# One load queue at the opening, 64x64 quarters of the array in local attention, and a new order of the work

### What is the reference?

```python
# x, ctx: (64, 64, 128); per batch row, 16 heads of 64
x = x + tanh(g_xattn) * xattn(ctx, layernorm(x), mask)
# xattn: both inputs layer-normed with weights, keys and values from both, masked softmax, @ Wout + bout
y = layernorm(x)
for l in range(2):                                          # the gated block, two layers
    h = shift_token(y)                 # second half of the channels moved one token on
    q, k, v = split(h @ wqkv[l])       # 8 heads of 64
    q, k = rotary(l2norm(q) * qs, l2norm(k) * ks)
    y = y + local_attention(q, k, v) @ wo[l]                # one causal window of 64 tokens
    h = (layernorm(shift_token(y)) * lg[l] + lb[l]) @ w1[l] + b1[l]
    a, g = split(h)                    # 341 each
    y = y + (a * gelu(g)) @ w2[l] + b2[l]
out = x + tanh(g_ffn) * y
```

### What does the change do?

- The query and key weights of the opening, two parts of 256 KB each, loaded by two queues, become three parts each (2, 2 and 4 of the eight head pairs), all in SyncE's queue and behind the first half of the tokens; the second half of the tokens comes before the last part.
- The qk products are grouped so that the two row halves of the array alternate and write to different banks; the statistics of four token groups are taken in one step instead of two of two; the warm-up before the first product goes from 13 to 21 products, with 2 and 3 more between the parts.
- The local scores of a tile are one call in which row halves and column halves of the array alternate over all four 64x64 quarters; the mixing likewise, with its result in another order of heads, which `wo` is reordered for on the host. The MLP's shift is four 64x64 products instead of two 128x64.
- `TURN` and `BANK` are new throughout: the last turn is 2686 instead of 2750.

```diff
@@ -26,7 +26,7 @@
-WARM_UP = 13
+WARM_UP = (21, 2, 3)
...
 TURN = {
...
-    "out_product": [1521, 1677, 1777, 1848, 2291, 2433, 2495, 2552],
...
-    "mlp_residual": [1915, 1957, 2087, 2109, 2664, 2670, 2739, 2750],
...
+    "out_product": [1572, 1660, 1748, 1816, 2286, 2389, 2429, 2486],
...
+    "mlp_residual": [1866, 1877, 2020, 2055, 2642, 2655, 2675, 2686],
...
-        A_GROUP_BANK = (0, 6, 1, 7)
-        A_ORDER = (0, 2, 1, 3)
+        QK_BANKS = (slice(0, 2), slice(6, 8))
...
-            half = NB // 2
-            for i, b in enumerate((slice(0, half), slice(half, NB))):
-                if i == 1:
-
-
-                    r = slice(HPB // 2, HPB)
-                    sp.dma_start(WqT[:, r, :], wqT[:, r, :]).then_inc(s_wq[1], 16)
-                    sp.dma_start(WkT[:, r, :], wkT[:, r, :]).then_inc(s_wk[1], 16)
+            def load_tokens(i):
+                b = slice(i * NB // 2, (i + 1) * NB // 2)
                 sp.dma_start(XC[0:SEQ, b, :], ctx_t[b].rearrange("b s d -> s b d")).then_inc(s_in[i], 16)
                 sp.dma_start(XC[SEQ:P, b, :], x[b].rearrange("b s d -> s b d")).then_inc(s_in[i], 16)
+
+            def load_query_weights(i, r):
+                sp.dma_start(WqT[:, r, :], wqT[:, r, :]).then_inc(s_wq[i], 16)
+                sp.dma_start(WkT[:, r, :], wkT[:, r, :]).then_inc(s_wk[i], 16)
+
+            load_tokens(0)
+            load_query_weights(0, slice(0, 2))
+            load_query_weights(1, slice(2, 4))
+            load_tokens(1)
+            load_query_weights(2, slice(4, 8))
...
-                sp.dma_start(Wo[l][:, :, :], wo[l].rearrange("(c p) o -> p c o", p=P)).then_inc(s_lo[l], 16)
+                sp.dma_start(Wo[l][:, :, :], wo[l]).then_inc(s_lo[l], 16)
...
             def qk_products(k):
-                g = A_ORDER[k]
-                pe.wait_ge(s_wq[k // 2], 16)
-                pe.wait_ge(s_wk[k // 2], 16)
-                r = slice(64 * (g // 2), 64 * (g // 2) + 64)
-                for i in range(4):
-                    hb = 4 * (g % 2) + i
-                    last = nc.tensor.matmul(bank[A_GROUP_BANK[g]][:, i * P:(i + 1) * P], WqT[r, hb, :], WkT[r, hb, :],
-                                            start=True, stop=True)
+                pe.wait_ge(s_wq[min(k, 2)], 16)
+                pe.wait_ge(s_wk[min(k, 2)], 16)
+                wait(pe, s_av, k - 1)
+                two = banks[:, QK_BANKS[k % 2], :]
+                for hb in (2 * k, 2 * k + 1):
+                    c = slice(hb % 2 * P, (hb % 2 + 1) * P)
+                    for e in range(2):
+                        r = slice(64 * e, 64 * e + 64)
+                        last = nc.tensor.matmul(two[:, e, c], WqT[r, hb, :], WkT[r, hb, :], start=True, stop=True)
                 last.then_inc(s_pa, 1)
...
-                        if q == 0 and i == 0 and k == 2:
-                            pe.wait_ge(s_av, 2)
-                        last = nc.tensor.matmul(at_bank[:, i * 256:(i + 1) * 256], l[:, 8 * hh + 2 * c + i, :],
+                        if q in (0, 2) and i == 0 and k == 2:
+                            pe.wait_ge(s_av, q // 2 + 1)
...
-            def score_product(i):
-
-                j, e = i // 2, i % 2
+            def score_product(j):
+
                 if j == 0:
                     pe.wait_ge(s_cb, 2)
-                at_bank = bank[take("s", i)]
-                nc.tensor.matmul(at_bank[:, 0:256].rearrange("p (c k) -> p c k", c=4), identb[:, :],
-                                 causal[:, None, :].to_broadcast([P, 4, SEQ]),
-                                 start=True, stop=False, skip_group_check=True)
+                of_heads = []
+                for e in range(2):
+                    of_heads.append(bank[take("s", 2 * j + e)])
+                    nc.tensor.matmul(of_heads[e][:, 0:256].rearrange("p (c k) -> p c k", c=4), identb[:, :],
+                                     causal[:, None, :].to_broadcast([P, 4, SEQ]),
+                                     start=True, stop=False, skip_group_check=True)
                 pe.wait_ge(A["fqe"], j + 1)
                 pe.wait_ge(A["fke"], j + 1)
-                r = slice(64 * e, 64 * e + 64)
                 for c in range(4):
                     for b in range(2):
-                        last = nc.tensor.matmul(
-                            at_bank[64 * b:64 * b + 64, c * SEQ:(c + 1) * SEQ],
-                            FT[r, c, 64 * b:64 * b + 64], FT[r, 4 + c, 64 * b:64 * b + 64],
-                            start=False, stop=(c == 3), skip_group_check=True)
-                last.then_inc(SC[e], 1)
+                        for e in range(2):
+                            r, to = slice(64 * e, 64 * e + 64), (b + e) % 2
+                            part = nc.tensor.matmul(
+                                of_heads[e][64 * to:64 * to + 64, c * SEQ:(c + 1) * SEQ],
+                                FT[r, c, 64 * to:64 * to + 64], FT[r, 4 + c, 64 * to:64 * to + 64],
+                                start=False, stop=(c == 3), skip_group_check=True)
+                            if c == 3 and b == 1:
+                                part.then_inc(SC[e], 1)
             def probs_transposed_f(i):
                 j, h = i // 2, i % 2
@@ -695,21 +701,24 @@
                                                Pf[:, j % 2, 2 * h + c, :, :], ident)
                 last.then_inc(TP[h], 1)
-            def values_mixed(i):
-                j, h = i // 2, i % 2
-                pe.wait_ge(TPE[h], j + 1)
-                if h == 0:
-                    pe.wait_ge(s_vx[j % 4], 32 * (j // 4 + 1))
-                at_bank = bank[take("o", i)]
-                for c in (2 * h, 2 * h + 1):
+            def values_mixed(j):
+
+                of_heads = []
+                for hh in range(2):
+                    pe.wait_ge(TPE[hh], j + 1)
+                    if hh == 0:
+                        pe.wait_ge(s_vx[j % 4], 32 * (j // 4 + 1))
                     for b in range(2):
-                        for e in range(2):
-                            r = slice(64 * e, 64 * e + 64)
-                            at = (c % 2) * P + 64 * b
+                        for to, e in ((0, 0), (1, 1), (0, 1), (1, 0)):
+                            if len(of_heads) == e:
+                                of_heads.append(bank[take("o", 2 * j + e)])
+                            r, c = slice(64 * e, 64 * e + 64), 2 * hh + to
+                            at = hh * P + 64 * b
                             values = V[r, j % 4, 2 * c + e, :] if e == b else VX[r, j % 4, c, :]
-                            last = nc.tensor.matmul(at_bank[r, at:at + 64], values,
+                            part = nc.tensor.matmul(of_heads[e][64 * to:64 * to + 64, at:at + 64], values,
                                                     PTf[r, c, 64 * b:64 * b + 64], start=True, stop=True)
-                last.then_inc(OP[h], 1)
+                            if hh == 1 and b == 1 and to != e:
+                                part.then_inc(OP[1 - to], 1)
             def out_product(j):
                 l = j // pairs
@@ -727,9 +736,12 @@
                 pe.wait_ge(A["res"], j + 1)
                 at_bank = bank[take("mh", j)]
                 y = Y[:, j % pairs, :]
-                nc.tensor.matmul(at_bank[:, 0:DIM // 2], ident, y[:, 0:DIM // 2], start=True, stop=True)
-                nc.tensor.matmul(at_bank[:, DIM // 2:DIM], shift, y[:, DIM // 2:],
-                                 start=True, stop=True).then_inc(M["h"], 1)
+                for h, moved in enumerate((ident, shift)):
+                    c = slice(h * DIM // 2, (h + 1) * DIM // 2)
+                    for b in range(2):
+                        r = slice(64 * b, 64 * b + 64)
+                        last = nc.tensor.matmul(at_bank[r, c], moved[r, r], y[r, c], start=True, stop=True)
+                last.then_inc(M["h"], 1)
...
             pe.wait_ge(s_one, 1)
-            warm_up(WARM_UP)
-            for k in range(2):
-                qk_products(k)
-                keys_transposed(k, k, bank[FIRST_KEYS_BANK[k]])
-            qk_products(2)
-            warm_up(3)
+            warm_up(WARM_UP[0])
+            qk_products(0)
+            warm_up(WARM_UP[1])
+            for t in range(2):
+                keys_transposed(t, t, bank[FIRST_KEYS_BANK[t]])
+            qk_products(1)
+            warm_up(WARM_UP[2])
             for q in range(4):
                 first_queries(q)
...
             act.dma_start(p1[:, :], pack1).then_inc(s_p1, 16)
-            act.dma_start(WqT[:, 0:HPB // 2, :], wqT[:, 0:HPB // 2, :]).then_inc(s_wq[0], 16)
-            act.dma_start(WkT[:, 0:HPB // 2, :], wkT[:, 0:HPB // 2, :]).then_inc(s_wk[0], 16)
             act.dma_start(mask_u8[:, :, :], mask[None, :, :]).then_inc(s_msk, 16)
...
             def outT_out(i):
-                j, h = i // 2, i % 2
-                act.wait_ge(OP[h], j + 1)
+                j, e = i // 2, i % 2
+                act.wait_ge(OP[e], j + 1)
```

(147 more changed lines are left out.)

119 lines of the change are left out of this document (32 added, 87 removed), and 46 rows, old and new, of the table BANK.

### What did one profiled run look like?

The page is one execution under the profiler, slowest core; times in us unless marked ns, Lnnn a source line. Parts: engine busy times, 40 slices in busy tenths (PEclk is TensorE's granted clock), DMA queues, the critical chain, the costliest instruction groups (busy, mean ns, idle before and its releaser), DMA issues.

```text
span 176.2 us, 4729 instructions; the slowest of 8 cores (174.0 to 176.2 us)
## 1 busy us (share of the span) xinstructions
PE 163.4 (93%) x1680; PEld 138.6 (79%) x1680; DVE 122.4 (70%) x357; ACT 120.7 (69%) x373; POOL 94.3 (54%) x119
## 2 busy tenths in 40 slices
PE   7549999999999999999989999989999999999773
PEld 2137899999989989888978888878788678789673
DVE  0059337978284566899989888654899999676651
ACT  3314265776964784374658899869698899994981
POOL 1026412626745089739577386588255788454700
PEclk9965579999999999999999999999999999999997
DMA  4997006800000070000000101100001000110011
GB/s 85 227 251 234 3 0 186 271 26 4 0 0 4 0 242 2 0 6 0 4 2 15 34 15 33 32 4 0 4 2 43 16 4 0 35 30 4 2 33 30
DMA packets 11117, 8.28 MB, mean 47 GB/s; under 512 B 4779, under 2 KB 9686, under 8 KB 11094
## 3 DMA queue, kind: packets, MB, share of 16 engines
q1 hardware_dynamic: 10660, 7.38, 15.3%
q10 hardware_dynamic: 434, 0.59, 1.9%
HBM read 6.66 MB, written 0.26 MB: 39 GB/s over the span
## 4 chain that ended last, share of the span: by engine, by line
PE 80%; DVE 6%; DMA 5%; issue 3%; ACT 2%; POOL 1%; SPq 0%; DVEq 0%; ACTq 0%; POOLq 0%
PE bank L633 10%; PE bank L564 8%; PE bank L537 8%; PE bank L587 6%; DMA XC<-in_x 5%; PE bank L598 5%; PE bank L681 5%; PE bank L721 5%; PE bank L577 4%; PE bank L746 4%; PE bank L710 4%; PE bank L612 3%; PE bank L494 3%; PE bank L773 3%; PE bank L694 2%
## 5 line engine op out<-in xcount | busy, mean ns | idle before, releaser
L1357 POOL TENSOR_TENSOR Pr<-Pr,rc 128x512 f32<-128x512 f32 x16 | 16.7, 1042 | 19.5 <-DVE rc L1064 19.4
L1373 POOL TENSOR_TENSOR qr<-rab 128x512 f32<-128x512 f32 x16 | 20.4, 1285 | 11.7 <-DVE rab L1111 11.7
L871 ACT ACTIVATE Pr<-bank,mx 128x128 f32<-128x128 f32 x64 | 22.6, 377 | 2.0 <-DVE mx L1059 2.0
L954 ACT ACTIVATE Pf<-bank,fb,rn 128x64 f32<-128x64 f32 x64 | 20.7, 416 | 1.3 <-DVE fb L1168 1.2
L1111 DVE TENSOR_TENSOR rab<-bank,RT 128x1024 f32<-128x1024 f32 x16 | 19.2, 1218 | 0.2 <-ACT sq L933 0.2
L564 PE MATMUL bank<-KT,QP 128*128 128x128 f32 x128 | 17.0, 277 | 0.0
L860 ACT ACTIVATE QP<-bank 128x512 f32<-128x512 f32 x16 | 9.6, 601 | 10.3 <-PE bank L537 9.9
L564 PEld LDWEIGHTS bank<-KT,QP 128*128 128x128 f32 x128 | 15.9, 191 | 0.6
L1069 DVE COPY PT<-bank 128x512 f32<-128x512 f32 x16 | 10.9, 683 | 5.3 <-PE bank L577 4.2
L1367 POOL TENSOR_TENSOR Pf<-Pf,fr 128x256 f32<-128x256 f32 x16 | 9.8, 616 | 8.4 <-DVE fr L1175 8.2
L1074 DVE COPY VC<-bank 128x512 f32<-128x512 f32 x16 | 10.8, 679 | 4.6 <-PE bank L587 3.9
(11 more groups left out here) (147 smaller groups left out, 516.2 us busy)
## 6 DMA issues: line engine op xcount, KB each, us to landing
W<-in_wqkv SPq DMA_DIRECT2D x2, 768.0 KB, 5.9
VX<-V SPq DMA_DIRECT2D x16, 64.0 KB, 2.1
W<-in_w SPq DMA_DIRECT2D x2, 341.0 KB, 7.4
pack<-in_pack SPq DMA_DIRECT2D x1, 552.0 KB, 9.3
Wv<-in_wv SPq DMA_DIRECT2D x2, 256.0 KB, 6.4
Wout<-in_wout SPq DMA_DIRECT2D x1, 512.0 KB, 8.3
Wo<-in_wo SPq DMA_DIRECT2D x2, 256.0 KB
XC<-in_ctx SPq DMA_DIRECT2D x2, 128.0 KB, 5.9
```

Of the source, the lines that this page charges most:

```text
L871: last = act.activation(Pr[:, u4, i, :], sv[:, i, :], ACT.Exp, bias=mx[:, u4, i:i + 1], accum_out=sm[:, u4, i:i + 1])
L954: last = act.activation(Pf[:, j % 2, c, e, :], bank[BANK["s"][i]][:, c * SEQ:(c + 1) * SEQ], ACT.Exp, bias=fb[:, j % 2, n:n + 1], scale=rn ...
L1357: pool.tensor_tensor(Pr[:, n % 4, :, :], Pr[:, n % 4, :, :], rc[:, n % 4, :, None].to_broadcast([P, 4, KEYS]), ALU.mult).then_inc(s_pn, 1)
L1373: return pool.tensor_tensor(qr[:, j % 2, w, :, :].rearrange("p h (s d) -> p h s d", s=2), cos, sin, ALU.add)
```

### What were the times without the change?

| | before |
|---|---|
| median of the runs | 177.27 us |
| profiled execution, its own time | 177.98 us |
| its span (slowest core; all 174.0 to 176.2) | 176.2 us |
| PE busy | 163.4 us, 93% |
| DVE busy | 122.4 us, 70% |
| ACT busy | 120.7 us, 69% |
| POOL busy | 94.3 us, 54% |
| chain that ended last, by engine | PE 80%, DVE 6%, DMA 5%, issue 3% |

### Did it help?

The edit saved 5.7% of the run time.

| | before | after |
|---|---|---|
| median of 4 runs | 177.06 us (176.79 to 178.34) | 167.20 us (166.34 to 168.40) |
| ratio to before | | 0.943, 95% interval 0.936 to 0.951 |
| span of the profiled execution, slowest core | 176.2 us | 165.6 us |
| PE busy | 163.4 us | 150.6 us |

A forecast was written before the change was run, and what follows sets the result against it. The prediction took TensorE to bound the kernel, busy for 163.4 of 176.2 us. It summed 177.3 - 5 (opening) - 2 (local attention) = 170.3 us, range 166.5 to 174.8.

The forecast's parts named there:

- 5 us saved: Opening: first tokens at the head of one queue, long warm-up and cheaper qk products together save 5 us.
- tokens could be normalised some 4 us earlier: Opening: with the first tokens at the head of one queue, normalising can start some 4 us earlier.
- the 21 warm-up products cost 0.44 us each and end near 10.3 us: Opening: 21 warm-up products at 0.44 us each end near 10.3 us, about when the products began before.
- earlier yet: Opening: queries end at about 20 us, 4.5 us earlier, and earlier yet where the unbroken warm-up lifts the clock sooner.
- at best half, but loads of weights and issue hold it back: Local attention: four quarters at best halve scores and mixing, 9 us over eight tiles; weight loads and issue hold that back.
- I count 2 us: Local attention: of at best 9 us over eight tiles, the four quarters save 2 us.
- other engines would swallow a part: Local attention: ScalarE, 90% busy or more through much of the second layer, limits the quarters' saving, counted as 2 us.
- The new order costs or saves little of its own: Whole kernel: the new order costs or saves little of its own; no size in the sum.
- The other side: Warm-up delays first products, fused calls wait for banks and heads, tail loses 2 us: 179.5 us; slower by over 1%: 0.05.

### Why was the prediction right, and which sizes were off?

The prediction was 170.3 us, in a range of 166.5 to 174.8; the kernel took 167.2 us. The direction and the range held, and so did the main mechanism: the larger part in the opening, the smaller in local attention. Both sizes were too low, and one step, that something holds the quarters back, missed.

**The main cause.** The opening is the main cause. With the new opening alone, everything behind it as before, the kernel took 170.3 us, 6.7 of the 9.9 us. Within it the order of the loads is the largest part. With the query weights put back into a second queue, the changed kernel took 171.87 us, 4.7 us more: the first tokens' statistics started at 8.7 us on the median core instead of 5.4, and around the end of that wait the clock of all eight cores fell to half for 3 to 7 us. The kernel before ran at half clock for some 10 to 14 us of its opening on every core, the changed one on one core of eight, for some 3 us. The Trainium skill, page "DMA: Bandwidth & Descriptors", section "Queues, rings and completion order", says that each DMA engine takes turns between the queues that have work for it, packet by packet; this trace agrees, since the tokens, first in their own queue in both kernels, were first worked on 3.2 us later when a second queue held weights.

**Opening, "5 us saved": too small.** By the kernel's time it was 6.7 us, and on the median core the first cross-attention scores began at 16.0 us instead of 24.1, 8.1 us earlier. The step that tokens could be normalised some 4 us earlier held: their statistics started at 5.4 us on the median core instead of 9.0. The term was mis-sized at the step after it, that the 21 warm-up products cost 0.44 us each and end near 10.3 us. They took 6.0 to 7.5 us in all and ended by 8.6 us on every core: the first ran at 0.43 us each, the later ones at 0.2. The rate had doubled before the real products came, so on seven of eight cores the qk products took 0.72 us for eight, not 1.0, and the queries ran mostly at 0.12 us a product instead of 0.21. The prediction had named this as an "earlier yet" and left it out of the sum. But the doubling is not the longer warm-up's merit: with 13 instead of 21 and the new loads the opening was 16.0 us all the same and the kernel took 166.25 us. Seven cores of eight with 21 and five of eight with 13 kept the full clock through the opening, through waits of up to 1.6 us; with the tokens late, TensorE stood still for 1.7 to 3.9 us and the clock fell to half around the end of it on every core. The rest of the opening's gain, 24.1 less 21.0 us, stays with the loads undone. Fewer and shorter qk products are the largest part of it that the traces show: one group less stands before the queries, and eight take 1.23 us at half clock where they took 2.07, so they did not quite halve at the same clock. What the longer warm-up gives when the tokens are late was not run.

**Quarters, "at best half, but loads of weights and issue hold it back": wrong in the second half.** Nothing held it back. The 32 score products of a tile went from two groups of 0.68 us to one of 0.69, and the mixing from 1.15 us to 0.70 where nothing interrupts it. Start to start that is about 15 ns a product instead of 30, an estimate from the length of a group of 16 or 32 less one product's 218 ns. The Trainium skill, page "TensorEngine Tiling (Array Packing)", section "Tiling Modes", says that different tiles can load weights and multiply in parallel; the trace agrees, at that rate.

**Quarters, "I count 2 us": too small.** With the local products run one row half at a time in the changed kernel it took 171.87 us, 4.7 us more than with the quarters. That other engines would swallow a part was right: on the cores at full clock 6.1 us of TensorE's work came back and the stretch behind the opening grew by 3.9 us, from 147.1 to 151.0. With the quarters TensorE has new waits, 1.1 to 1.2 us each in total, on the probabilities from GpSimd, on ScalarE's copies of them and on the rotated keys. The prediction had no term for the clock: without the quarters it fell to half for some 3 to 7 us in the second layer on six cores of eight, which cost 1.2 us more on the median core.

**"The new order costs or saves little of its own": right at full clock.** The stretch behind the opening took 151.3 us in the old order and 151.0 us in the new one when neither had the quarters, and 147.1 us with both. In time the new order without the quarters was 1.6 us slower than the old one (171.87 against 170.3); six of its cores had the clock falls in the second layer, none of the old order's, which is the likely reason. Whether the quarters needed the new order stays open. Half of the local scores left out under the old order took 2.4 us of work from TensorE and moved the time by 0.1 us (170.18 against 170.3); but under the new order, too, a coarser alternation of the quarters that cost 2.2 us of work moved that stretch by only 0.5 us.

**The other side** (179.5 us, the warm-up holds the first products back and the fused calls wait for their banks) did not come: the first qk products started at 7.4 to 9.7 us against 7.5 to 11.0, and in the profile no wait for a bank stands among TensorE's larger ones. Its sum does not close either: 177.3 and the 2 us lost in the tail give 179.3, and the waits for banks have no price of their own.

### What carries over to other kernels?

Put what the longest chain needs first into one queue and in small parts, and keep other queues empty until it has landed; here a load at the head of its own queue was in use 3.2 us later when a second queue held weights. A gap that a late load leaves on TensorE can be paid for twice, as waiting and as half clock behind it. Small products that alternate over all four quarters of the array ran at twice the rate of two quarters here, but of 6.1 us of work only 3.9 reached the end, and savings of 2 us next to nothing. Before comparing two kernels, compare their clocks core by core: a fall on most cores looked like a cost of the order until the cores without it were read.

### What did the runs show of the hardware that was not expected?

- **A clock drop on one core costs the whole kernel.** After the change, seven cores ran at the full rate from the first qk products on and reached the first scores at 15.6 to 16.2 us. On core 7 the first qk products started 1.2 to 2.3 us later than on the others, after an idle stretch of 2.3 us, and 1.6 us after TensorE had started again the clock fell to 0.50 for some 3 us:

```profile
11.40:14.70 3.30, 3.30 (x17) 2.44 (x17) 2.69 (x8) 1.95 (x5) 0.84 (x2) 0.50 0.97 297
14.70:17.40 2.70, 2.62 (x21) 2.35 (x20) 2.62 (x11) 1.75 (x3) 1.06 (x1) 1.00 0.68 227
```

  It reached the first scores at 18.5 us and was the slowest core, 165.6 us against 163.1 on the median of the first die. In each of the four runs the slowest core is the one with the lowest mean clock, 0.987 to 0.990, and ends 0.9 to 3.2 us after the next; the runs spread from 166.3 to 168.4 us. With the coarser alternation of the quarters no core was under 0.994, and the four runs took 165.5 to 165.9 us.
- **The granted clock of the profile does not show the start of the warm-up.** Its row reads 1.00 from 1.0 to 4.0 us, where seven products took 3.0 us (0.43 us each), and 1.00 from 5.8 to 7.4 us, where eight took 1.6 us (0.2 us each). Durations are the safer witness there.
- **Two cores with the same waits can differ in clock.** With the local products one row half at a time, a core whose TensorE had waited 0.72 and 0.52 us fell to half clock at 145 us, and one with waits of 0.71 and 0.52 us did not; the first took 1.2 us longer for the stretch behind the opening.
- **Overlap reaches across short groups.** Taking the quarters in pairs of four products at a time, the mixing of a tile still took 0.75 us, near the 0.70 of the full alternation; one row half over 16 products took 0.97.
